# Cross-attention on one core: another sharing of the last group's end, and another order at the start and in the first head

## What was changed

Start of `project`: the first two products wait for the lo part of one quarter of x at a time and no longer for all four; the loads of v's weights and bias move behind the loads of the first kv. First head of `attend`: VectorE's two first additions go behind the maxima of both phases. Last group: VectorE's `add_late` is left for head 2 only; for head 3 GpSimd adds two pairs of tiles (`add_pairs`) and TensorE accumulates these with `first3` in PSUM. The group before has its variance, root and normalisation moved ahead on GpSimd and ScalarE, and VectorE's and ScalarE's last steps are put in another order.

```diff
             sp.dma_start(bqk[:, 0, :], bq).then_inc(consts_in, 16)
             sp.dma_start(bqk[:, 1, :], bk).then_inc(consts_in, 16)
-            sp.dma_start(bv_sb[:, :], bv.rearrange("(a o) -> a o", a=1).broadcast_to([P, C])).then_inc(consts_in, 16)
             load_w(1, wkT)
-            load_w(2, wvT)
 
...
                         load_kv(b, 2 * o + 1)
                     if first and o == 2:
+                        load_w(2, wvT)
+                        sp.dma_start(bv_sb[:, :], bv.rearrange("(a o) -> a o", a=1).broadcast_to([P, C])
+                                     ).then_inc(bv_in, 16)
                         store_masks(0)
...
                 query_weight_hi(o)
             cast_mask(0)
-            act.wait_ge(consts_in, 48)
+            act.wait_ge(consts_in, 32)
             act.wait_ge(wq_lo_done, CT)
...
                 query_weight_lo(o)
             take_mask(0)
-            dve.wait_ge(consts_in, 48)
+            dve.wait_ge(consts_in, 32)
 
...
                     if last:
                         first_heads(TILES + i)
+                if first:
+                    dve.wait_ge(bv_in, 16)
                 for i in range(TT):
...
         @block.tensor
         def _(pe):
-            def products(b, t, pairs):
+            def products(b, t, pairs, part_done=None):
 
                 wait(pe, evac_done, TPB * b + t - BANKS + 1)
                 for n, (lhsT, rhs) in enumerate(pairs):
+                    if part_done is not None and n % 3 == 0:
+                        pe.wait_ge(part_done, n // 3 + 1)
                     mm = pe.matmul(ps[t % BANKS][:, :], lhsT, rhs, start=(n == 0), stop=(n == len(pairs) - 1))
...
                         pe.wait_ge(lo_done, 8 * b + 4 + 4 * n)
                     for i in range(TILES):
-                        if first and n == 0 and i < NH:
-                            pe.wait_ge((first_lo, lo_done)[i], CT)
                         if first and n == 0 and i % NH == 0:
...
                             pairs += parts(w_hi[:, n, c, out], w_lo[:, n, c, out],
                                            in_hi[:, 4 * n + c, cols], in_lo[:, 4 * n + c, cols])
-                        products(b, TILES * n + i, pairs)
+                        whole = not first or n or i >= NH
+                        products(b, TILES * n + i, pairs, None if whole else (first_lo, lo_done)[i])
                         if last:
...
                 for half, cols in enumerate(halves()):
                     if late:
-                        pe.wait_ge(late_total, 2 * (GH - LATE) - 1 + half)
-                    for h in range(GH):
+                        pe.wait_ge(late_total, half + 1)
+                    for h in range(GH - 1 if late else GH):
                         mm = pe.matmul(qk_max[h * HD:(h + 1) * HD, mx.SUM_PAIR, half, :], ones[:, :],
                                        added[:, h, cols], start=True, stop=True)
+                    if late:
+                        pe.wait_ge(pairs_added, 2)
+                        pe.wait_ge(first_added, 2 * (4 * f + GH) - 1 + half)
+                        rest = (last5[:, cols], added[:, GH - 1, cols], first3[:, (GH - 1) % 2, cols])
+                        for n, part in enumerate(rest):
+                            mm = pe.matmul(qk_max[(GH - 1) * HD:GH * HD, mx.SUM_PAIR, half, :], ones[:, :], part,
+                                           start=(n == 0), stop=(n == len(rest) - 1))
                     mm.then_inc(sums_ready, 1)
...
 
             def mean_squared(f):
-                act.wait_ge(scaled, 2 * f + 2)
+                act.wait_ge(scaled, 2 * f + 1)
                 wait(act, prod_done, 2 * f)
...
                         if p == 0 and has_head(g, j + 1) and (j or exists(g - 1)):
                             square_v(g, j + 1)
+                        if p == 0 and j == GH - 1 and is_last(g):
+                            mean_squared(g - 1)
                         if p == 0 and j:
...
                             root(g - 2)
                         if p == 1 and j == 3 and is_last(g):
-                            mean_squared(g - 1)
+                            relu(g - 1)
                             normalise(g - 1)
-                            normalise_last()
+                            root(g - 1)
 
             over_groups(act, body)
             take_pv(LAST, GH - 1)
+            normalise_last()
             take_sums(LAST)
-            relu(LAST - 1)
-            root(LAST - 1)
             for half in range(2):
                 mean_squared_last(half)
-            for half in range(2):
                 root_last(half)
...
                                 if p == 0:
                                     add_first(g, j, half)
-                                elif j < GH - 1:
+                                elif j == LATE:
                                     add_late(j, half)
-                        else:
+                        elif j or exists(g - 1):
                             add_first(g, j, p)
+                        elif p == PHASES - 1:
+                            for half in range(2):
+                                add_first(g, j, half)
                         if is_last(g) and (j, p) == (1, 1):
...
             over_groups(dve, body)
             turn_mask()
-            for half in range(2):
-                add_late(GH - 1, half)
             turn_sums(0)
             invert_last(0)
-            turn_sums(1)
             mask_recip(0)
-            invert_last(1)
             turn_recip(0)
-            mask_recip(1)
             for r in regrouped:
...
             dve.wait_ge(std_done, LAST)
             mean_last(0)
+            turn_sums(1)
+            invert_last(1)
+            square_last(0)
+            mask_recip(1)
+            variance_last(0)
             turn_recip(1)
-            square_last(0)
             mean_last(1)
-            variance_last(0)
             square_last(1)
+            times_std_last(0)
             variance_last(1)
-            for half in range(2):
-                times_std_last(half)
-                plus_mean_last(half)
+            plus_mean_last(0)
+            times_std_last(1)
+            plus_mean_last(1)
 
...
                 pool.tensor_tensor(added[:, j, :], last5[:, :], first3[:, j % 2, :], ALU.add).then_inc(totalled, 1)
 
+            def add_pairs():
+
+                j, head = GH - 1, 4 * LAST + GH - 1
+                pool.wait_ge(totalled, 4 * LAST + LATE)
+                pool.wait_ge(sums_ready, 2 * LAST)
+                for n, to in enumerate((last5[:, :], added[:, j, :])):
+                    kt = 4 + 2 * n
+                    pool.wait_ge(probs_ready, 2 * KT * head + 2 * kt + 4)
+                    pool.tensor_tensor(to, probs[:, j % 2, kt, :], probs[:, j % 2, kt + 1, :], ALU.add
+                                       ).then_inc(pairs_added, 1)
+
             def divide(f):
...
 
             def variance(f):
+                pool.wait_ge(scaled, 2 * f + 2)
                 pool.wait_ge(meansq_done, f + 1)
...
                     if j == 3 and exists(g - 1):
                         divide(g - 1)
+                    if j == GH - 1 and is_last(g):
+                        variance(g - 1)
+                        add_pairs()
                     if not late:
...
 
             over_groups(pool, body)
-            variance(LAST - 1)
             times_std(LAST - 1)
```

More of the change, by code:

```diff
@@ L257, in project @@
         consts_in = sem("consts_in")
+        bv_in = sem("bv_in")
         raw_in = [sem(f"raw_in{i}") for i in range(4)]
@@ L762, in attend @@
         late_total = sem("late_total")
+        pairs_added = sem("pairs_added")
         sums_ready = sem("sums_ready")
```

## The computation

```python
q = einsum('oc,bct->bot', Wq, x) + bq        # x, kv: (8, 512, 1024) float32, 16 heads of 32
k = einsum('oc,bct->bot', Wk, kv) + bk
v = einsum('oc,bct->bot', Wv, kv) + bv
...
attn = softmax(where(kv_mask, (q * scale) @ k, -inf), axis=-1)
mean = attn @ v
std = sqrt(relu(attn @ (v * v) - mean * mean))
out = (masked_instance_norm(x) * std + mean) * mask
```

## Baseline

| what | value |
|---|---|
| median of 3 runs | 2564.06 us (2563.24 to 2566.47) |
| profiled execution, its own time | 2567.86 us |
| its span in the profile | 2566.1 us |
| mean granted TensorE clock | 0.993 |
| TensorE busy (matmul) | 2521.8 us, 98% |
| VectorE, ScalarE, GpSimd busy | 2126.6, 1635.6, 1868.4 us |
| one VectorE maximum, L151 | 680 ns |
| one GpSimd addition of 128x1024, L1304 | 2380 ns |

### Its profile

How to read it: one execution, slowest core, us unless ns; L and a number is a source line. 1 busy time by engine, 2 the same in 40 slices (tenths; PEclk the granted TensorE clock), 3 DMA queues, 4 the chain that set the end, 5 groups by cost and what they waited for, 6 DMA issues and landing times.

```text
span 2566.1 us, 46885 instructions
## 1 busy us (share of the span) xinstructions
PE 2521.8 (98%) x11008; PEld 1467.7 (57%) x11008; DVE 2126.6 (83%) x3337; ACT 1635.6 (64%) x2997; POOL 1868.4 (73%) x793
## 2 busy tenths in 40 slices
PE   8999999999999999999999999999999999999995
PEld 6888888865555555555555555555555555555552
DVE  6555555579999999999999999999999998999997
ACT  5333333235777777777777776777777777777775
POOL 1000000027899999999999999999999999999994
PEclk9999999999999999999999999999999999999997
DMA  8666666633344333333443333334333343344332
GB/s 278 231 226 231 231 226 220 224 111 76 93 108 107 101 100 104 104 100 101 108 108 105 106 102 100 100 104 107 104 103 103 103 103 102 100 107 106 102 86 74
DMA packets 221086, 327.68 MB, mean 128 GB/s; under 512 B 88892, under 2 KB 141116, under 8 KB 221048
## 3 DMA queue, kind: packets, MB, share of 16 engines
q1 hardware_dynamic: 221048, 327.23, 43.5%
HBM read 190.55 MB, written 101.94 MB: 114 GB/s over the span
## 4 chain that ended last, share of the span: by engine, by line
PE 76%; DVE 1%; issue 0%; ACT 0%; POOLq 0%; POOL 0%; DVEq 0%
PE pv L966 35%; PE qk_max L141 20%; PE score L954 18%; PE qk_max L979 2%; DVE added L1145 1%; DVE first L1135 0%; DVE maxima L151 0%; ACT probs L1027 0%; POOLq L718 0%; POOL x_sb L1321 0%; DVE mean_ L1209 0%; DVE sq L1219 0%; ACT L1061 0%; DVE probs L1176 0%; ACT std L1061 0%
## 5 line engine op out<-in xcount | busy, mean ns | idle before, releaser
L151 DVE TENSOR_REDUCE maxima<-qk_max 128x1 f32<-128x512 f32 x2048 | 1248.3, 680 | 151.6 <-PE qk_max L141 140.6
L1027 ACT ACTIVATE probs<-score 128x512 f32<-128x512 f32 x2032 | 1022.9, 623 | 239.6 <-PE score L954 232.6
L966 PE MATMUL pv<-probs,vv_sb 128*64 128x512 f32 x4096 | 936.6, 599 | 0.0
L1294 POOL TENSOR_TENSOR last<-last,probs 128x1024 f32<-128x1024 f32 x378 | 901.2, 2384 | 32.4
L141 PE MATMUL qk_max<-k_sb,q_sb 97*128 97x512 f32 x2048 | 836.2, 410 | 2.2 <-PEq L212 1.2
L954 PE MATMUL score<-q_sb,k_sb 99*128 99x512 f32 x2032 | 807.5, 398 | 0.6 <-ACT probs L1027 0.6
L1290 POOL TENSOR_TENSOR last<-probs 128x1024 f32<-128x1024 f32 x126 | 299.3, 2375 | 602.1 <-ACT probs L1027 602.1
L966 PEld LDWEIGHTS pv<-probs,vv_sb 128*64 128x64 f32 x4096 | 271.7, 137 | 527.5 <-issue 480.9
L141 PEld LDWEIGHTS qk_max<-k_sb,q_sb 97*128 97x128 f32 x2048 | 388.4, 190 | 281.9 <-issue 205.3
L1135 DVE TENSOR_REDUCE first<-probs 128x512 f32<-128x1536 f32 (+1 forms) x256 | 492.0, 1922 | 4.0 <-ACT probs L1027 4.0
L954 PEld LDWEIGHTS score<-q_sb,k_sb 99*128 99x128 f32 x2032 | 386.2, 190 | 106.9 <-ACT probs L1027 32.6
(11 more groups left out here) (87 smaller groups left out, 1726.6 us busy)
## 6 DMA issues: line engine op xcount, KB each, us to landing
q_sb<-q_hi SPq DMA_DIRECT2D x256, 128.0 KB
k_sb<-k_hi SPq DMA_DIRECT2D x256, 128.0 KB
raw<-kv SPq DMA_DIRECT2D x32, 512.0 KB, 3.3
q_hi<-out_hi SPq DMA_DIRECT2D x32, 512.0 KB, 2.7
q_lo<-out_lo SPq DMA_DIRECT2D x32, 512.0 KB, 4.0
k_hi<-out_hi SPq DMA_DIRECT2D x32, 512.0 KB, 2.7
k_lo<-out_lo SPq DMA_DIRECT2D x32, 512.0 KB, 3.5
v_rows<-v_sb SPq DMA_DIRECT2D x64, 256.0 KB, 3.3
```

Source lines behind the costliest of these rows:

```text
L151: dve.tensor_reduce(self.maxima[:, at:at + 1], self.qk_max[:, (n // 2 + 1) % 2, n % 2, :], AX_X, ALU.max).then_inc(self.max_taken, 1)
L966: mm = pe.matmul(pv[64 * half:64 * half + 64, :], vv_sb[:, j, kt, :], probs[:, j % 2, kt, cols], start=(kt == 0), stop=(kt == KT - 1))
L1027: act.activation(probs[:, j % 2, kt, cols], score_at(g, j, i), ACT.Exp, scale=SCALE).then_inc(probs_ready, 1)
L1294: pool.tensor_tensor(last5[:, :], last5[:, :], probs[:, j % 2, kt, :], ALU.add).then_inc(last_added, 1)
```

## Timing with the edit

Change in run time: -0.52%.

The changed kernel takes 2552.00 us (median of 5 runs, 2551.93 to 2552.84) where the kernel before took 2564.59 us in the same session (5 runs, 2563.24 to 2566.47): 12.6 us less, ratio 0.9948 with a 95% interval of 0.9937 to 0.9959. It lies 1.5 us above the upper end of the predicted range and 7.4 us above the predicted time.

The account below looks back on a forecast made before the run. TensorE is busy for 98% of the span, so the change can act only where it waits: end 14.5 us, first head 3.5 and start 1.5 sum to 19.5 us, giving 2544.6 us, range 2539.5 to 2550.5.

Parts of the forecast that it names:

- The end: Last group, behind the last product: mean_ about 17 us earlier, less about 2.5 us of longer tail; gain 14.5 us.
- The tail behind mean_: From mean_ to the end, 7.2 us before; the second half's turn, reciprocal and mask add about 2.5 us.
- The sum: In the end: root near 2533.5, GpSimd's two operations near 2538.4, mean_ near 2539.2, about 17 us earlier.
- The first head: First head of `attend`: TensorE's 1.01 us wait for a maximum falls away, perhaps the low clock too; 3.5 of 5.4 us counted.
- those 9 us: First head, behind the wait: matmuls of 0.63 us and more against 0.40, at half the clock, costing about 4.4 us.
- The start: Start of `project`: first product 4.2 us earlier, but k products wait for VectorE's in_lo; 1.5 us counted.
- both small terms: The gains counted at the first head, 3.5 us, and at the start, 1.5 us.

## Looking back

### Why the prediction was right in kind and missed its range

**The main cause of the 12.6 us is the end of the last group.** The change with its end alone, on the start and first head of before, took 2552.77 us where the kernel before took 2566.36: 13.6 us. In its trace the last eviction is followed by 19.4 us instead of 32.7. In that end two things were chained before: VectorE's additions ahead of the last sums, and behind the sums the root of the group before, which held GpSimd and through it VectorE's mean_. With only the root put back behind the sums the changed kernel took 2560.00 us, and the span ended 27.7 us behind the last eviction: the early sums with the rest of the rearranged end are worth 5.0 us, and taking the root out from behind them, once they are early, is worth 8.3. The root moved with the sums left late was not run; VectorE stood idle for 5.96 us ahead of mean_ in the kernel before, so by that row it would have been worth at most about 6 us (an estimate).

**The end was forecast at 14.5 us and gave 13.3 in the trace: the chain was read rightly, one wait was left out.** The tail behind mean_ grew by 2.1 us (forecast about 2.5). But mean_ itself came 15.4 us earlier against the last eviction, not 17. The sum let GpSimd's two operations behind the root come last, done 5.0 us behind the last eviction. They were done 4.8 us behind it; VectorE's own chain, which the sum did not add up, came last and let mean_ begin at 7.6 us. It held a wait for which the sum had no term: VectorE's addition of 128x512 took 2.43 us instead of 0.69, because GpSimd had started its addition of 128x1024 half a microsecond before (2525.24 to 2527.61), and VectorE's finished only at 2528.16. With GpSimd's additions made to wait for it, VectorE's took 0.69 again and mean_ came 1.4 us earlier. The Trainium skill, "SBUF — State Buffer", section "Who interferes with whom", says that a VectorE instruction with two inputs in SBUF and a GpSimd instruction that reads SBUF exclude one another, and that the one issued second is blocked until the other is done. The trace agrees: 0.55 us from the end of GpSimd's addition to the end of VectorE's. That mean_ began at 2539.28, where about 2539.2 had been forecast, is luck: the last product had been evicted 1.68 us earlier than in the trace from which the forecast was read.

**The first head was forecast at 3.5 us; the median shows 0.6, which cannot be told from nothing.** This is the step that failed. It took a stretch of nearly 9 us with matmuls of 0.63 us, read in one execution, as a cost of the order and so as a thing that the new order could win back. With the first head's order alone the kernel took 2565.80 us against 2566.36, ratio 0.9997 (0.9988 to 1.0006, from 3.1 us less to 1.5 us more). And in the kernel with the end alone, whose first head is that of before, TensorE waited the same 1.02 us for a maximum and the granted clock stayed at 1.00 from 548 to 565, where the profiled execution of before shows 0.80.

The price was wrong too. The forecast halved those 9 us and put the low clock at 4.4 us. From the first maximum of `attend` to the products of the second head's first phase, the execution with the low clock took 20.52 us and the old order at full clock 17.87: the low clock cost 2.65 us. A granted clock of 0.80 over the 17 us from 548 to 565 is 6.8 us at the lower level, half the full clock, and not nearly 9. And at full clock the maxima behind the wait stood 0.60 us apart, not half of the 0.85 at the low clock, because VectorE's pace held them: its eight maxima took 4.88 us in the one execution and 4.86 in the other. Nor does the wait fall away. The new order takes 17.65 us for the same stretch at full clock, 0.2 less than the old, because VectorE's two additions, put off, hold TensorE in the second head by 0.3 to 0.7 us in the five traces that have it.

The Trainium skill, "TensorE: Matmul & The Clock Gate", section "What's actually happening", says of a kernel's start that the number of slow matmuls of one and the same kernel differs from run to run. The traces here show the like in the first head, with 0.80 and 1.00 for the same order.

**The start was forecast at 1.5 us; it is worth nothing that these runs can measure.** The start alone took 2565.75 us against 2566.36, ratio 0.9997 (0.9988 to 1.0006), so a gain of 1.5 us is neither seen nor ruled out. The forecast saw that most of the 4.2 us won at the first product would end in the wait ahead of the k products, but laid that wait to VectorE, busy until 25.8. In the trace of before VectorE stood idle for 1.97 us after that, and for 1.23 us more until ScalarE had rounded the first part of kv; ScalarE was late because of its own wait. In all eight traces the first k product begins 8.09 or 8.10 us behind an eviction on ScalarE that waits for the store of q_lo to land. This eviction starts at 28.90 to 29.34 in the three traces with the old start and at 27.95 to 29.15 in the five with the new: the earlier first product hardly hastens it. What would hasten the store was not tried.

The changed kernel's trace has the first product 4.15 us earlier, the first k product 1.39 us earlier, and `attend` 1.09 us later, with the clock at 0.50 from 36 to 40. That trace alone would have made the start a loss of 1.1 us to the clock. It isn't shown: the old start has been seen with the same wait (3.56 us) and a clock of 0.79 in the stretch 36 to 44, and keeping TensorE busy in the wait held the clock at 1.00 there and left the time at 2552.16 us.

**The base.** Every duration of the sum was read from an execution of 2567.86 us and its gains were taken off a median of 2564.06. The low clock in the first head belonged to that long execution, so part of what was to be taken off was not in the median. The other runs of the kernel before fit this, though they have no trace: of 36 on two chips, 24 show a mean granted clock of 0.994, and the 12 with 0.992 or 0.993 took 2.1 us longer in the mean on the one chip and 3.0 on the other.

Of the 6.9 us by which 19.5 was too much, the first head is 3.5, the start 1.5 and the end 1.2, if both small terms are put at nothing; the rest, 0.7 us, is within the scatter of the medians. That it would be faster was forecast at 0.95, and it was. The range was too narrow because the two small terms, 5 us together, were counted as gains, though one hung on a clock seen in one execution and the other on a wait that had been laid to the wrong engine.

### What to carry to other kernels

Where an end is set by a chain over several engines, look for the work of an earlier stage that stands in an engine's order behind the last stage's results: with the last sums already early, moving that was worth 8.3 of 13.3 us here. A stretch of matmuls at low clock in one profiled execution isn't a cost of the code until a second execution of the same code shows it, and where another engine sets the pace, half of the stretch is not its price (here 2.65 us of 9); take the gains off the execution from which they are read, or leave the clock out of the sum. When work is shared out to GpSimd, look which VectorE additions run at the same time: one of 0.69 us became one of 2.43 on the path that set the end. And where an earlier start is lost in a later wait, follow that wait back through the traces: here the first k product stood 8.1 us behind one eviction, and that behind a store, in all eight.

### What the runs showed that was not expected

The granted clock behind one and the same wait of TensorE differed between executions: behind 3.5 to 3.6 us ahead of the k products it was 0.64 from 36 to 44 in the changed kernel, 0.58 with the start alone, and 0.79 with the first head's order alone, with the root put back and with GpSimd's additions made to wait; and behind 1.0 us in the first head, from 548 to 565, it was 0.80 in one and 1.00 in two others. The kernel before spread over 4.8 us in 21 runs of one session (2564.12 to 2568.87), the changed one over 0.9 us in 5 of another. The kernels with the old first head spread over 2.0 to 5.2 us and those with the new one over 0.9 to 3.0; whether the order does that was not tested.
